# Attention of a macaron block: sums over e in four column groups of TensorE, then a projection in row groups

## Chip, cores, metric

The kernel runs on one core of one Trainium2 chip. The metric is the device time of one execution in microseconds. It is given as the median of three runs.

## What is computed

x has 32 sequences of 256 tokens with 128 features, float32, so 8192 tokens. Three layers follow each other, each with a residual and each fed by a layer norm without weights: half an FFN, an attention layer with a decaying state, half an FFN.

```
x = x + 0.5 * ffn(layernorm(x))
x = x + attn(layernorm(x))
x = x + 0.5 * ffn(layernorm(x))

ffn(x)  = gelu(x @ bin(w1).T + b1) @ bin(w2).T + b2      # 128 -> 512 -> 128, bin(w) = mean|w| * sign(w)
attn(x): q, k, v = x @ q_w.T, x @ k_w.T, x @ v_w.T       # 16 heads h of 8 features e (q, k) or f (v)
         lc   = sigmoid(tanh(x @ cs_w1.T + cs_b1) @ cs_w2.T + cs_b2)         # 128 -> 32 -> 16
         lam  = clip(sigmoid(decay) * (1 + 0.2 * lc), 0, 0.9995)             # one per token, h and e
         S[h,e,f](t) = lam[h,e](t) * S[h,e,f](t-1) + k[h,e](t) * v[h,f](t)   # a scan over the tokens
         y[h,f](t)   = sum over e of q[h,e](t) * S[h,e,f](t)
         return y @ o_w.T
```

## The kernel before

It is written with one program per engine and explicit semaphores. The tokens are cut into NB = 8 blocks of BLK = 1024 (HALVES are the two halves of 512). x stays in SBUF with tokens on partitions (x_res), and each layer adds its result to it. A block is normalised two blocks ahead, transposed by TensorE through the two-bank PSUM tensor `turn`, and kept with features on partitions. Every use of `turn` has a number (turn_ffn, turn_first, turn_attn, L63 to L78), and a use can be filled only when `turn_drained` has reached its number: the order of the uses is fixed by hand. In an attention block it is in, q, k, c1, v, out, c2. `work` (two buffers) and `acc` are the other PSUM tensors.

An FFN block has NJ = 4 parts j of 128 hidden features. TensorE makes a part (`hidden`, L749), ScalarE applies gelu (L415), and the result is split in a high and a low fp32r half: the high one on ScalarE (L424) or VectorE (L609), the low one on GpSimd (L283) or VectorE (L615). TensorE multiplies both halves (`down`, L760), and `turn_out` (L743) transposes the result for `add_result` (L586), in which VectorE adds it to x_res.

An attention block has E = 8 steps f, one for each feature f of v. In the states of step f the partitions are the 128 pairs (h, e).

- TensorE spreads v of feature f over e (`spread_v`, L818) into work[f % 2]. It may do so once the scan of step f-2 is done.
- VectorE multiplies by k (L666) and scans over the tokens (L683) into state[f % 4].
- GpSimd multiplies by q into qS[f % 4] (L301).
- TensorE sums over e and projects in one go, three steps later (`out_proj`, L826): acc += o_wT[:, f, :].T @ qS. The weights o_wT have 128 rows (h, e), equal over e, and 128 output features. Each f has two float32 matmuls of 512 columns, and each of those is two passes in the profile.
- At f = 3 ScalarE copies acc of the block before to yT (L377), and at f = 5 TensorE transposes yT (`turn_out`, L743, L703): eight transposes into `turn`. They wait for yT, and for the use before: v must be drained.

TensorE takes its work in the order written. In step f it issues spread_v(f), then the step's use of `turn` (in at 0, q, k, c1, v at 1 to 4), then out_proj(f - 3), then at f = 5 turn_out, and at f = 6 the c2 projection. VectorE also has an order by hand: in step 4 multiply, scan, then the low half of v (`split_v_lo`, L598 to L604, which drains use v); in step 5 multiply, scan, then `add_result` of the use out (L589); statistics of the next norm in steps 0 to 3. In the last attention block there is no v, and out waits for the use in.

The decay network (`project` on TensorE L807, on ScalarE L446) is laid out so that its results lie on all 128 partitions. c1: cs_w1 is repeated four times, the result is 128 x 1024 (four equal copies of 32 features). ScalarE applies tanh over 1024 columns (L464) and rounds (L467), and GpSimd makes the low half (`split_c1_lo`, L260, L267). c2: one fp32r pass for each half of the tokens.

`blocks` (L193) and `blocks_landed` (L205) write the eight blocks as block 0, a hardware loop of two iterations over two blocks each (blocks 1 to 4), and blocks 5 to 7 unrolled. Inside the loop, addresses and semaphore counts are computed from the loop register.

```
                    if f >= LAG:
                        out_proj(n, f - LAG)
                    elif not first:
                        out_proj(n - 1, f - LAG + E)

                    if f == 5:
                        turn_out(turn_attn(n, "out", last), NB + n - 1, 1 - par)
```

Of the kernel before, what the change touches and what calls it, by code (L numbers as in the profile page):

```python
# [27 lines left out]
P = 128  # L28
# [5 lines left out]
def macaron(nc, x, q_w, k_w, v_w, o_w, cs_w1, cs_b1, cs_w2, cs_b2, decay, w1, b1, w2, b2, out):  # L34
# [11 lines left out]
    assert REP == 4  # L46
# [32 lines left out]
    with ExitStack() as ctx:  # L79
# [29 lines left out]
        c1 = c2  # L109
        c1_parts = xT_lo[:, 0, :]  # L110
# [25 lines left out]
        cs_w2_parts = sb("cs_w2_parts", [P, REP, DH], F32R)  # L136
        cs_w1T = sb("cs_w1T", [P, P])
        cs_w2T = sb("cs_w2T", [P, P], F32R)
# [7 lines left out]
        pick = qS[:, 3, :].rearrange("p (f c) -> p f c", f=E)  # L146
        pick_v = sb("pick_v", [P, E // 2, P], F32R)
        o_wT = sb("o_wT", [P, E, D])
# [30 lines left out]
        w2_hi_done = sem("w2_hi_done")  # L179
        w2_lo_done = sem("w2_lo_done")  # L180
        c1_hi_done = sem("c1_hi_done")
        c1_lo_done = sem("c1_lo_done")
# [10 lines left out]
        def blocks(eng, body):  # L193

            body(0, 0, True, False)
            with eng.Fori(0, (NB - 4) // 2) as i:
                body(i * 2 + 1, 1, False, False)  # L200
                body(i * 2 + 2, 0, False, False)
            for n in range(NB - 3, NB):
                body(n, n % 2, False, n == NB - 1)

        def blocks_landed(eng, body):  # L205

            eng.wait_ge(x_load[0], 16 * 2)
            body(0, 0, True, False)
            with eng.Fori(0, (NB - 4) // 2) as i:
                for half in (0, 1):  # L210

                    eng.wait_ge(x_load[1 - half], 16 * (i + 2 + half))
                    body(i * 2 + 1 + half, 1 - half, False, False)
            for n in range(NB - 3, NB):
                if n + 2 < NB:
                    eng.wait_ge(x_load[n % 2], 16 * ((n + 2) // 2 + 1))
                body(n, n % 2, False, n == NB - 1)
# [23 lines left out]
        def _(pool):  # L241
# [18 lines left out]
            def split_c1_lo(m, before, count):  # L260

                pool.wait_ge(before, count)
                pool.wait_ge(c1_hi_done, m + 1)
                nc.gpsimd.tensor_tensor(c1_parts[P // 2:P, :], c1[P // 2:P, :], c1_parts[P // 2:P, :].bitcast(F32),  # L267
                                        ALU.subtract).then_inc(c1_lo_done, 1)
                pool.wait_ge(c1_lo_done, m + 1)

            inverse_std(0, 0)
            pool.wait_ge(w2_hi_done, REP // 2)
            for a in range(1, REP, 2):
                nc.gpsimd.tensor_tensor(cs_w2_parts[:, a, :], cs_w2_sb[:], cs_w2_parts[:, a - 1, :].bitcast(F32),
                                        ALU.subtract).then_inc(w2_lo_done, 1)
            inverse_std(1, 1)

            def ffn(phase):
# [8 lines left out]
                blocks(pool, body)  # L287
# [17 lines left out]
            split_c1_lo(0, pool_lo_done, NB * (NJ - 1))  # L305
            blocks(pool, attn)
# [4 lines left out]
        def _(act):  # L311
# [15 lines left out]
            def prep_ffn():  # L327
# [14 lines left out]
                for a in range(0, REP, 2):  # L342
                    nc.scalar.copy(cs_w2_parts[:, a, :], cs_w2_sb[:]).then_inc(w2_hi_done, 1)
# [18 lines left out]
            def prep_out():  # L362
                act.wait_ge(prep_pe, 3)
                nc.scalar.copy(o_wT[:].rearrange("p a b -> p (a b)"), acc[:]).then_inc(prep_act, 1)
                act.wait_ge(prep_dve, PREP_DVE)
# [41 lines left out]
            def ffn(phase):  # L407
# [29 lines left out]
                else:  # L437
                    blocks(act, body)
# [7 lines left out]
            def project(what, use, par, n):  # L446
# [253 lines left out]
        def _(pe):  # L700
# [106 lines left out]
            def project(what, use, m=0):  # L807

                pe.wait_ge(turn_drained, use)
                if what == "c2":  # L810
                    pe.wait_ge(c1_lo_done, m + 1)
# [86 lines left out]
```

## Time and profile before

| | |
|---|---|
| three runs | 560.76 us (median), 559.35 and 563.83 us |
| span of the profiled execution | 558.3 us |
| first FFN, attention, second FFN in it | 115 us, 296 us, 110 us, roughly |
| mean granted TensorE clock | 0.942 of full speed |

The profile was taken in one execution. The page gives its span, from the first to the last instruction, and no separate total; the median of the runs is 2.5 us above that span. Engines in the rows: PE is TensorE's matmuls, PEld its weight loads, DVE VectorE, ACT ScalarE, POOL GpSimd. The start of an instruction is in us from the start of the span, then its duration. A group "x4" in a timeline is four instructions in a row, with the time from the start of the first to the end of the last. What stands in brackets is the engine's idle time before it and what ended it.

### The profile page before, as it was taken

How to read it: one execution, taken by the hardware profiler on the slowest of the kernel's cores; microseconds unless marked ns; L12 is line 12 of the kernel's file. 1: busy time of each engine (PE TensorE's matmuls, PEld its weight loads, DVE VectorE, ACT ScalarE, POOL GpSimd, SP SyncE). 2: the span in 40 equal slices, each digit the busy share in tenths (PEclk: the TensorE clock that was granted, in tenths of full speed). 3: DMA queues.
4: the chain of work that ended last, by engine and by line, in shares of the span. 5: the costliest groups of instructions: out<-in, count | busy, mean ns of one | idle time of the engine just before them, and what ended most of it. 6: DMA issues, size and time to landing. Idle time of an engine off the chain costs nothing. (4 is left out here: it accounts for less than half of the span.)

```text
span 558.3 us, 5230 instructions
## 1 busy us (share of the span) xinstructions
PE 421.4 (75%) x1455; PEld 247.0 (44%) x1455; DVE 502.5 (90%) x702; ACT 272.8 (49%) x342; POOL 330.4 (59%) x177
## 2 busy tenths in 40 slices
PE   2787887777778878878788788687957867677794
PEld 2565665554325333334343333342523345555572
DVE  6699999985799999999999999999999489999963
ACT  3867667765434333432343334323402166777782
POOL 2466666663267485585674855756747465666662
PEclk9979889999798989989989999999788888999998
DMA  8400000000000000000000000000000000111122
GB/s 220 144 2 0 0 0 1 1 0 1 1 0 0 1 1 0 0 0 0 0 0 0 0 2 0 0 1 0 0 1 1 1 0 0 39 38 38 38 76 75
DMA packets 18756, 9.50 MB, mean 17 GB/s; under 512 B 1068, under 2 KB 18608, under 8 KB 18736
## 3 DMA queue, kind: packets, MB, share of 16 engines
q1 hardware_dynamic: 16640, 8.39, 5.3%
q10 hardware_dynamic: 2096, 0.87, 0.6%
q8 instruction: 9, 0.15, 0.1%
q14 instruction: 11, 0.09, 0.1%
HBM read 5.07 MB, written 4.19 MB: 17 GB/s over the span
## 5 line engine op out<-in xcount | busy, mean ns | idle before, releaser
L301 POOL TENSOR_TENSOR qS<-qT,state 128x1024 f32<-128x1024 f32 x64 | 151.3, 2364 | 120.0 <-DVE state L683 100.9
L283 POOL TENSOR_TENSOR gelu_lo<-state,gelu_hi 128x1024 fp32r<-128x1024 f32 x48 | 115.8, 2414 | 65.0 <-ACT gelu_hi L424 34.8
L683 DVE TENSOR_TENSOR_SCAN state<-lam,work 128x1024 f32<-128x1024 f32 x64 | 146.1, 2282 | 3.2 <-DVE lam L659 0.7
L832 PE MATMUL acc<-qS,o_wT 128*128 128x512 f32 x256 | 132.4, 643 | 2.6 <-POOL qS L301 2.6
L415 ACT ACTIVATE state<-work,b_sb,alpha 128x1024 f32<-128x1024 f32 x64 | 77.3, 1209 | 23.8 <-PE work L757 23.5
L666 DVE TENSOR_TENSOR work<-work,kT 128x1024 f32<-128x1024 f32 x64 | 77.6, 1212 | 0.3
L832 PEld LDWEIGHTS acc<-qS,o_wT 128*128 128x128 f32 x256 | 52.0, 206 | 56.8 <-issue 47.9
L822 PE MATMUL work<-v_parts,pick_v 128*128 128x512 f32 x128 | 48.9, 465 | 33.5 <-DVE state L683 32.9
L403 ACT ACTIVATE xn<-x_res,neg_mean_rstd,rstd 128x128 f32 (+1 forms) x92 | 37.8, 483 | 69.7 <-POOL neg_mean_rstd L257 69.7
L703 PE MATMUL turn<-ident,yT 128*128 128x128 f32 x192 | 30.3, 309 | 49.8 <-DVE v_parts L602 24.9
L575 DVE TENSOR_SCALAR xn<-x_res,neg_mean,rstd 128x128 f32<-128x128 f32 (+1 forms) x100 | 56.1, 628 | 10.0 <-POOL rstd L254 10.0
L770 PE MATMUL acc<-gelu_hi,sign2T 128*128 128x512 f32 x128 | 57.2, 447 | 7.4 <-DVE gelu_lo L615 5.3
L756 PE MATMUL work<-xT_hi,sign1T 128*128 128x512 f32 x128 | 55.6, 434 | 6.3 <-DVE xT_lo L595 5.1
L609 DVE CAST gelu_hi<-state 128x1024 fp32r<-128x1024 f32 x32 | 42.2, 1318 | 13.7 <-ACT state L415 13.7
L822 PEld LDWEIGHTS work<-v_parts,pick_v 128*128 128x128 f32 x128 | 21.0, 200 | 72.6 <-DVE state L683 68.5
L757 PE MATMUL work<-xT_lo,sign1T 128*128 128x512 f32 x128 | 53.1, 415 | 0.0
L703 PEld LDWEIGHTS turn<-ident,yT 128*128 128x128 f32 x192 | 24.2, 157 | 62.9 <-issue 25.9
L771 PE MATMUL acc<-gelu_lo,sign2T 128*128 128x512 f32 x128 | 51.7, 404 | 0.0
L254 POOL TENSOR_TENSOR rstd<-var_eps,minus_half 128x8 f32<-128x8 f32 x24 | 39.3, 1639 | 19.1 <-DVE var_eps L564 19.1
L542 DVE BATCH_NORM_STATS2 bn<-x_res 128x6 f32<-128x128 f32 (+1 forms) x192 | 40.0, 277 | 2.4 <-DMA x_res<-in_L_attn_x 2.4
L703 PE MATMUL turn<-ident,xn 128*128 128x128 f32 x192 | 27.7, 291 | 14.0 <-DVE x_res L589 13.2
L589 DVE TENSOR_TENSOR x_res<-x_res,turn 128x1024 f32 (+1 forms) x24 | 28.9, 1206 | 8.9 <-PE turn L703 8.9
(86 smaller groups left out, 558.6 us busy)
## 6 DMA issues: line engine op xcount, KB each, us to landing
x_res<-in_L_attn_x SPq DMA_DIRECT2D x8, 512.0 KB, 4.8
out<-x_res SPq DMA_DIRECT2D x8, 512.0 KB, 3.2
qS<-in_L_ffn_w ACTq DMA_DIRECT2D x2, 256.0 KB
state<-in_L_attn_q_w ACTq DMA_DIRECT2D x1, 64.0 KB
state<-in_L_attn_k_w ACTq DMA_DIRECT2D x1, 64.0 KB
state<-in_L_attn_v_w ACTq DMA_DIRECT2D x1, 64.0 KB
state<-in_L_attn_o_w ACTq DMA_DIRECT2D x1, 64.0 KB
cs_w_sb<-in_L_attn_cs_w ACTq DMA_DIRECT2D x1, 64.0 KB
```

What stands on the lines that cost most here:

```text
L283: nc.gpsimd.tensor_tensor(gelu_lo[:, j, :], gelu[:, j, :], gelu_hi[:, j, :].bitcast(F32), ALU.subtract).then_inc(pool_lo_done, 1)
L301: nc.gpsimd.tensor_tensor(qS[:, f % NP, :], qT[:, par, :], state[:, f % NP, :], ALU.mult).then_inc(qS_done, 1)
L415: nc.scalar.activation(gelu[:, j, :], work[:, j % 2, :], ACT.Gelu, bias=b1_sb[:, j:j + 1], scale=alpha1[:, j:j + 1]).then_inc(work_drained, 1)
L575: ins = nc.vector.tensor_scalar(xn[:, par, t, :], x_res[:, tile(n, t), :], neg_mean[:, par, t:t + 1], rstd[:, par, t:t + 1], ALU.add, ALU. ...
L666: nc.vector.tensor_tensor(work[:, f % 2, :], work[:, f % 2, :], kT[:, par, :], ALU.mult).then_inc(kv_done, 1)
L683: nc.vector.tensor_tensor_scan(state[:, f % NP, :], lam[:, par, :], work[:, f % 2, :], 0.0, ALU.mult, ALU.add).then_inc(work_drained, 1)
L703: ins = nc.tensor.transpose(dst[:, t * P:(t + 1) * P], src_of(t), ident[:])
L756: nc.tensor.matmul(work[:, j % 2, half], w, xT_hi[:, par, half], start=True, stop=False)
L757: ins = nc.tensor.matmul(work[:, j % 2, half], w, xT_lo[:, par, half], start=False, stop=True)
L770: nc.tensor.matmul(acc[:, half], w, gelu_hi[:, j, half], start=(j == 0), stop=False)
L822: ins = nc.tensor.matmul(work[:, f % 2, half], pick_v[:, f % (E // 2), :], v_parts[:, par, f // (E // 2), half], start=True, stop=True)
L832: ins = nc.tensor.matmul(acc[:, half], o_wT[:, f, :], qS[:, f % NP, half], start=(f == 0), stop=(f == E - 1))
```

## The change

- **Sum over e first.** `sum_heads` takes the place of the old `out_proj` at every step f. Its weights `sum_e` have 128 rows (h, e) and 32 columns, of which 16 are used for even and 16 for odd f. It runs four matmuls of 256 tokens, one for each group of 32 output partitions (column groups). acc then holds, on partitions 32g to 32g+31, the token quarter g: y of two features f times 16 heads, for each pair i of features in its own 256 columns.
- **Then the projection.** The new `out_proj`, at f = 5 where `turn_out` was, takes yT as the stationary operand and o_wT (32 rows per quarter) as the moving one, so that the tokens come out on partitions and no transpose is left. It is 32 float32 matmuls with 32 rows and 128 columns. Quarters 0 and 2 come in turns, then, after a semaphore (`pair_done`) that waits for all of them, quarters 1 and 3. The first block of the second FFN also has it, for the last attention block. `turn_out` stays for FFN results.
- **Decay network in groups.** c1 is four column-group matmuls of 256 tokens, the tanh is over 256 columns, and the rounding and the low half go. c2 is four row-group float32 matmuls of 256 columns, also in two pairs with a semaphore.
- **Preparation.** o_wT is half as large (four matmuls in place of eight, a copy of 512 columns in place of 1024), cs_w2 is copied four times on ScalarE in place of two times there and two times on GpSimd, and the selection matrices are made by one memset, two reductions and four copies in place of eight copies.
- **Unrolled.** All blocks are written out, with no loop.

```diff
+            def sum_heads(n, f):
                 pe.wait_ge(qS_done, n * E + f + 1)
                 if f == 0:
                     pe.wait_ge(yT_done, 2 * (NB + n))
-                for half in HALVES:
-                    ins = nc.tensor.matmul(acc[:, half], o_wT[:, f, :], qS[:, f % NP, half],
-                                           start=(f == 0), stop=(f == E - 1))
+                i, a = divmod(f, 2)
+                for g in range(REP):
+                    ins = nc.tensor.matmul(acc[g * DH:(g + 1) * DH, i * QTR:(i + 1) * QTR], sum_e[:, a, :],
+                                           qS[:, f % NP, g * QTR:(g + 1) * QTR], start=(a == 0), stop=(a == 1))
                 ins.then_inc(qS_used, 1)
+
+            def out_proj(use, g, par, pairs):
+                pe.wait_ge(yT_done, 2 * (g + 1))
+                pe.wait_ge(turn_drained, use)
+                for low in (0, 1):
+                    if low == 1:
+                        pe.wait_ge(pair_done, pairs + 1)
+                    for t in range(2):
+                        for i in range(E // 2):
+                            for q in (low, low + 2):
+                                rows = slice(q * DH, (q + 1) * DH)
+                                col = i * QTR + t * P
+                                ins = nc.tensor.matmul(turn[:, (2 * q + t) * P:(2 * q + t + 1) * P],
+                                                       yT[rows, par, col:col + P], o_wT[rows, i, :],
+                                                       start=(i == 0), stop=(i == E // 2 - 1))
+                    ins.then_inc(pair_done if low == 0 else turn_filled, 1)
...
                     if f == 5:
-                        turn_out(turn_attn(n, "out", last), NB + n - 1, 1 - par)
+                        if first:
+                            turn_out(turn_attn(n, "out", last), NB + n - 1, 1 - par)
+                        else:
+                            out_proj(turn_attn(n, "out", last), NB + n - 1, 1 - par, 2 * n)
...
-            def project(what, use, m=0):
+            def project(what, use, pairs=0):
                 pe.wait_ge(turn_drained, use)
+                if what == "c1":
+                    for g in range(REP):
+                        ins = nc.tensor.matmul(turn[g * DH:(g + 1) * DH, 0:QTR], cs_w1T[:, 0:DH],
+                                               xT[:, g * QTR:(g + 1) * QTR], start=True, stop=True)
+                elif what == "c2":
+                    for g in (0, 2, 1, 3):
+                        rows = slice(g * DH, (g + 1) * DH)
+                        if g == 1:
+                            pe.wait_ge(pair_done, pairs + 1)
+                        ins = nc.tensor.matmul(turn[:, g * QTR:(g + 1) * QTR], cs_w2T[rows, :], c1[rows, :],
+                                               start=True, stop=True)
+                        if g == 2:
+                            ins.then_inc(pair_done, 1)
...
-                    nc.scalar.activation(c1[:], turn[:], ACT.Tanh, bias=cs_b1_sb[:, 0:1]
+                    nc.scalar.activation(c1, turn[:, 0:QTR], ACT.Tanh, bias=cs_b1_sb[:, 0:1]
                                          ).then_inc(turn_drained, 1)
-                    act.wait_ge(turn_drained, use + 1)
-                    nc.scalar.copy(c1_parts, c1[:]).then_inc(c1_hi_done, 1)
...
-                    if f == 5 and not last:
-                        split_c1_lo(n + 1, qS_done, n * E + f)
...
-        def blocks(eng, body):
-            body(0, 0, True, False)
-            with eng.Fori(0, (NB - 4) // 2) as i:
-                body(i * 2 + 1, 1, False, False)
-                body(i * 2 + 2, 0, False, False)
-            for n in range(NB - 3, NB):
-                body(n, n % 2, False, n == NB - 1)
+        def blocks(body):
+            for n in range(NB):
+                body(n, n % 2, n == 0, n == NB - 1)
```

## Rows read from the trace of the kernel before

**Rows 1.** The page, part 1: busy time, share of the span, instructions of each engine.

```profile
PE 421.4 (75%) x1455; PEld 247.0 (44%) x1455; DVE 502.5 (90%) x702; ACT 272.8 (49%) x342; POOL 330.4 (59%) x177
```
**Rows 2.** Windows by stage: length, each engine's busy us, granted clock, DMA share, GB/s.

```profile
23.50:138.00 114.50, 88.17 (x372) 62.73 (x372) 102.22 (x198) 78.88 (x88) 73.53 (x41) 0.94 0.00 1
...
143.70:439.50 295.80, 232.52 (x626) 110.50 (x625) 291.14 (x279) 100.60 (x135) 179.52 (x86) 0.94 0.00 0
...
448.40:558.30 109.90, 79.48 (x364) 58.41 (x364) 92.31 (x160) 72.71 (x80) 67.14 (x36) 0.95 0.13 39
```
**Rows 3.** Groups of instructions by line: count, busy us, mean ns, idle before.

```profile
L832 PE MATMUL acc<-qS,o_wT 128*128 128x512 f32 x256 | 132.4, 643 | 2.6 <-POOL qS L301 2.6
...
L267 POOL TENSOR_TENSOR xT_lo<-c,xT_lo 64x1024 fp32r<-64x1024 f32 x8 | 18.9, 2360 | 8.1 <-ACT xT_lo L467 7.2 <-POOL qS L301 0.6
```
**Rows 4.** Timeline, attention block 2, f = 4 to 6: start us, duration, engine, line.

```profile
200.69 1.88 PE L832 MATMUL acc<-qS,o_wT 128*128 128x512 f32 x4
...
203.54 2.46 DVE L602 TENSOR_TENSOR v_parts<-turn,v_parts 64x1024 fp32r<-64x1024 f32 x2
...
206.06 1.55 PE L703 MATMUL turn<-ident,yT 128*128 128x128 f32 x8 [3.49 <-DVE v_parts L602]
...
207.26 1.20 PE L822 MATMUL work<-v_parts,pick_v 128*128 128x512 f32 x2
...
209.50 1.20 DVE L589 TENSOR_TENSOR x_res<-x_res,turn 128x1024 f32 x1
...
210.83 0.72 PE L815 MATMUL turn<-xT_lo,cs_w2T 128*128 128x512 f32 x2
```
**Rows 5.** Windows in the same block, before and after TensorE's restart.

```profile
202.60:206.05 3.45, 0.00 (x0) 0.00 (x0) 3.37 (x4) 1.51 (x4) 3.37 (x3) 1.00 0.00 0
...
206.60:209.90 3.30, 3.30 (x10) 2.13 (x8) 3.27 (x3) 1.13 (x3) 2.61 (x3) 0.50 0.00 0
```
**Rows 6.** Timeline of TensorE alone: the start, and attention block 6.

```profile
18.32 1.95 PE L727 MATMUL acc<-projT,qS 128*128 128x128 f32 x16
...
392.12 1.94 PE L703 MATMUL turn<-ident,yT 128*128 128x128 f32 x8 [3.65 <-DVE v_parts L602]
```
**Rows 7.** Timeline: last attention block, then first block of the second FFN.

```profile
424.90 3.51 PE L832 MATMUL acc<-qS,o_wT 128*128 128x512 f32 x4
...
431.20 1.20 DVE L589 TENSOR_TENSOR x_res<-x_res,turn 128x1024 f32<-128x1024 f32 x1
...
454.65 1.06 PE L703 MATMUL turn<-ident,yT 128*128 128x128 f32 x8 [3.69 <-DVE xT_lo L595]
...
458.80 1.21 DVE L589 TENSOR_TENSOR x_res<-x_res,turn 128x1024 f32<-128x1024 f32 x1
```
**Rows 8.** Timeline: end of the weight preparation and the first gelu_hi of VectorE.

```profile
20.31 1.01 ACT L364 COPY o_wT<-acc 128x1024 f32<-128x1024 f32 x1 [0.51 <-PE acc L727]
...
23.48 1.80 DVE L609 CAST gelu_hi<-state 128x1024 fp32r<-128x1024 f32 x1 [3.89 <-ACT state L415]
```
**Rows 9.** Timeline: between the first FFN and attention.

```profile
131.77 1.98 PE L815 MATMUL turn<-xT,cs_w1T 128*128 128x512 f32 x4 [0.38 <-DVE x_res L589]
...
133.79 1.11 ACT L464 ACTIVATE c<-turn,cs_b_sb 128x1024 f32<-128x1024 f32 x1 [3.77 <-PE turn L815]
...
134.96 1.98 PE L815 MATMUL turn<-xT,v_wT 128*128 128x512 f32 x4 [0.26 <-ACT c L464]
```
**Rows 10.** Timeline of VectorE: a looped and an unrolled attention block.

```profile
270.87 1.51 DVE L564 SCALAR_TENSOR_TENSOR var_eps<-var_eps,diff 128x8 f32<-128x8 f32 x1
...
345.17 1.43 DVE L564 SCALAR_TENSOR_TENSOR var_eps<-var_eps,diff 128x8 f32<-128x8 f32 x1
```
**Rows 11.** Timeline of VectorE: three looped blocks of the second FFN.

```profile
469.54 3.69 DVE L575 TENSOR_SCALAR xn<-x_res,neg_mean,rstd 128x128 f32 x6 [0.60 <-POOL rstd L254]
...
483.83 3.72 DVE L575 TENSOR_SCALAR xn<-x_res,neg_mean,rstd 128x128 f32 x6 [0.60 <-POOL rstd L254]
...
497.51 3.72 DVE L575 TENSOR_SCALAR xn<-x_res,neg_mean,rstd 128x128 f32 x6 [0.59 <-POOL rstd L254]
```

More of the change, by code:

```diff
@@ L45, in macaron @@
     REP = P // DH
-    assert REP == 4
+    QTR = BLK // REP
+    assert REP == 4 and DH == 2 * HEADS
     LAG = 3
@@ L304, in _ @@
             ffn(0)
-            split_c1_lo(0, pool_lo_done, NB * (NJ - 1))
-            blocks(pool, attn)
+            blocks(attn)
             ffn(1)
@@ L341, in prep_ffn @@
                 act.wait_ge(w_attn_load, 16 * (N_LOADS - N_FFN_LOADS))
-                for a in range(0, REP, 2):
-                    nc.scalar.copy(cs_w2_parts[:, a, :], cs_w2_sb[:]).then_inc(w2_hi_done, 1)
+                for a in range(REP):
+                    nc.scalar.copy(cs_w2_rep[:, a, :], cs_w2_sb[:]).then_inc(w2_rep_done, 1)
                 act.wait_ge(prep_pe, 1)
@@ L363, in prep_out @@
                 act.wait_ge(prep_pe, 3)
-                nc.scalar.copy(o_wT[:].rearrange("p a b -> p (a b)"), acc[:]).then_inc(prep_act, 1)
+                nc.scalar.copy(o_wT[:].rearrange("p a b -> p (a b)"), acc[:, 0:E // 2 * D]).then_inc(prep_act, 1)
                 act.wait_ge(prep_dve, PREP_DVE)
@@ L437, in ffn @@
                 else:
-                    blocks(act, body)
+                    blocks(body)
                 if phase == 0:
@@ L495, in _ @@
             ffn(0)
-            blocks(act, attn)
+            blocks(attn)
             result_attn(1, NB * E)
@@ L693, in _ @@
             decay_of(0, 0, 0)
-            blocks(dve, attn)
-            blocks(dve, ffn(1))
+            blocks(attn)
+            blocks(ffn(1))
             add_result(TURN_LAST, NB - 1)
@@ L725, in prep_out @@
                 pe.wait_ge(prep_dve, PICKS)
-                for f in range(E):
-                    ins = nc.tensor.matmul(acc[:, f * P:(f + 1) * P], pick[:, f, :], projT[:, 3, :],
+                for i in range(E // 2):
+                    ins = nc.tensor.matmul(acc[:, i * P:(i + 1) * P], pick[:, i, :], projT[:, 3, :],
                                            start=True, stop=True)
@@ L798, in body @@
                             down(phase, n - 1, j - DOWN_LAG + NJ, False)
-                        if j == NJ - 1 and not (phase == 0 and first):
+                        if j == NJ - 1 and phase == 1 and first:
+                            out_proj(turn_ffn(phase, n, "out"), 2 * phase * NB + n - 1, 1 - par, 2 * NB - 1)
+                        elif j == NJ - 1 and not first:
                             turn_out(turn_ffn(phase, n, "out"), 2 * phase * NB + n - 1, 1 - par)
-                blocks(pe, body)
+                blocks(body)
                 for m, j in enumerate(range(NJ - DOWN_LAG, NJ)):
@@ L805, in ffn @@
                         project(("c1", "v", "c2")[m], turn_first(("c1", "v", "c2")[m]))
-            def project(what, use, m=0):
+            def project(what, use, pairs=0):
                 pe.wait_ge(turn_drained, use)
-                if what == "c2":
-                    pe.wait_ge(c1_lo_done, m + 1)
-                w, src = {"q": (projT[:, 0, :], xT), "k": (projT[:, 1, :], xT), "v": (v_wT[:], xT),
-                          "c1": (cs_w1T[:], xT), "c2": (cs_w2T[:], c1_parts)}[what]
-                for half in HALVES:
-                    ins = nc.tensor.matmul(turn[:, half], w, src[:, half], start=True, stop=True)
+                if what == "c1":
[12 more added lines that the diff above has]
+                else:
+                    w = {"q": projT[:, 0, :], "k": projT[:, 1, :], "v": v_wT[:]}[what]
+                    for half in HALVES:
+                        ins = nc.tensor.matmul(turn[:, half], w, xT[:, half], start=True, stop=True)
                 ins.then_inc(turn_filled, 1)
@@ L861, in _ @@
             ffn(0)
-            blocks(pe, attn)
+            blocks(attn)
             for f in range(E - LAG, E):
-                out_proj(NB - 1, f)
+                sum_heads(NB - 1, f)
             ffn(1)
@@ L869 @@
 N_LOADS, N_FFN_LOADS = 13, 4
-PICKS = 8
+PICKS = 1 + 2 + 4
 SIGNS = PICKS + 4 + 2
```

64 lines of the change are left out of this document (25 added, 39 removed).

## The prediction

> **What bounds the kernel now.** I read the page first, for the engines' shares: VectorE is busy 90% of the span, TensorE 75%, GpSimd 59% [rows 1]. Such shares are averages, so the windows by stage came next. In attention VectorE is busy 291.1 of 295.8 us, 98%; TensorE 232.5 us, GpSimd 179.5 us and ScalarE 100.6 us have room [rows 2]. In each FFN VectorE is busy 102.2 of 114.5 us and 92.3 of 109.9 us, beside GpSimd and ScalarE [rows 2]. So attention, over half of the time, is one unbroken string of VectorE instructions. What the change takes from TensorE, ScalarE and GpSimd there is worth nothing by itself; what it may do is make VectorE wait. The view that decides is therefore the timeline around the place where VectorE takes a result from TensorE: step f = 5, where `out` is produced.
>
> In block 2 VectorE finishes the low half of v at 206.0 (203.54 + 2.46). Only then is `turn` free, and TensorE begins the transposes at 206.06, after 3.49 us idle. VectorE meanwhile runs the multiply and the scan of step 5 and adds the result at 209.50, with no wait [rows 4]. The time that TensorE has from start to need is 209.50 - 206.06 = 3.44 us. The transposes use 1.55 us of it, so 1.9 us are spare.
>
> **The change, part by part.**
>
> *The new out_proj, in blocks 1 to 6.* It stands at the same place, behind the same wait. It has 4 quarters x 2 x 4 = 32 float32 matmuls of 128 columns. A float32 matmul is two passes: the old o_wT preparation, eight matmuls, is 16 records [rows 6]. So there are 64 passes in place of eight transposes. Those 16 passes took 1.95 us at the full clock; taking off the last one's own tail of about 0.2 us, a pass costs 0.107 to 0.11 us. Eight 128-column transposes at the low clock took 1.94 us [rows 6], which is 0.21 to 0.22 each, double. Two things are unknown: the clock, and whether the two quarters that alternate run beside each other.
>
> The clock: in this block TensorE had 3.45 us without any work at clock 1.00, and the clock then fell to 0.50, the 1.2 GHz level, for 3.30 us [rows 5]. In block 6 all eight transposes already ran at that level [rows 6]. The idle time is longer after the change: the last work before it is out_proj(2), 1.88 us [rows 4], whose successor takes no more, and only if the column groups do not overlap does it take the same. So the start is nearly sure to be at the low level.
>
> Overlap: no row shows two matmuls at once, so the bounds are one and two at a time. The ends are: 64 x 0.107 / 2 = 3.4 us (two at a time, 2.4 GHz); 64 x 0.107 = 6.8 us (one at a time at 2.4 GHz, or two at a time at 1.2 GHz); 64 x 0.213 = 13.7 us (one at a time, 1.2 GHz). I take 6.8 us: it is the 16-pass row scaled, and what a low clock with two at a time gives as well. Add 0.2 us for the hold between the pairs (the first pair must drain) and 0.2 us for the last drain: 7.2 us. VectorE then waits 7.2 - 3.44 = 3.8 us in each of six blocks: 22.8 us. Nothing hides it, since its next multiply needs `spread_v(6)`, which stands behind out_proj in TensorE's order (it started at 207.26, directly after the transposes, [rows 4]), and takes about as long as the add.
>
> The Trainium skill, "TensorEngine Tiling (Array Packing)", Key Properties, says that tiles work independently, so different row groups can load and multiply in parallel. By it two at a time is right, and the sum would be 3.4 us at the high and 6.8 us at the low level. The same section says that a change of tiling mode drains the engine; by it a few tenths are added at each switch between full, column and row mode, which the spare time of TensorE elsewhere covers.
>
> *The last attention block.* Here out does not wait for v. TensorE came to it only after out_proj(2), 424.90 to 428.4 at the low clock, and VectorE needed it at 431.20 [rows 7]. The column-group sums have 8 passes of 256 columns in place of 4 of 512, so between the same time and half of it: out_proj starts between 426 and 428. From 427: 427 + 7.2 - 431.2 = 3.0 us of wait (1.5 to 4.5).
>
> *The first block of the second FFN.* The transposes began at 454.65, VectorE added at 458.80 [rows 7], 4.15 us later: 7.2 - 4.15 = 3.0 us late. Part comes back, as VectorE's conversions next to it wait for GpSimd, which goes on meanwhile. I take 2 us (0 to 4).
>
> *sum_heads.* The old out_proj has 256 passes in 132.4 us of busy time [rows 3]. The new one takes between half and all of it, on an engine that is not the bound. Value 0. What it costs if its cover goes: it makes the clock fall more often, which is in the range above. GpSimd, busy 179.5 of 295.8 us [rows 2], may get its qS buffers back earlier, which is worth 0 for the same reason.
>
> *c1 and c2 inside attention.* c1 becomes shorter on TensorE and ScalarE, and GpSimd loses eight low halves of 2.36 us [rows 3]; all of it lies beside VectorE, 0. c2 was two passes, 0.72 us [rows 4]. It becomes 8 passes of 256 columns, 0.213 us each at 2.4 GHz: 0.9 to 1.7 us, 1.7 to 3.4 at 1.2 GHz. spread_v(7) is queued behind it, and VectorE wants that a multiply and a scan (3.4 us) later: 0, at worst 1 us a block. VectorE's lam needs c2 only in the next block.
>
> *Between the first FFN and attention* this chain is open. c1 ran from 131.77, tanh from 133.79 for 1.11 us, v from 134.96 [rows 9]. c1 with a quarter of the columns on ScalarE ends some 0.7 us earlier there, without its wide matmuls 1 us earlier on TensorE: v starts 1.6 us earlier. c2 takes back 0.9 us. Net -0.7 us (-1.5 to +0.5).
>
> *Preparation.* Eight passes fewer, 8 x 0.107 = 0.9 us, of which 0.5 us lies before ScalarE is free; the copy of o_wT (1.01 us) halves; two small copies are added (0.2 us). VectorE's first gelu_hi at 23.48, which waited 3.89 us for ScalarE [rows 8], comes 0.7 us earlier (0 to -1.2).
>
> *Unrolling.* In looped attention blocks VectorE's L564 takes 1.51 us, in unrolled ones 1.43 us [rows 10]: it waits for GpSimd's running instruction, which starts a little later in the loop. Three such places (L551, L564, L656) in four looped blocks: 12 x 0.08 = -1.0 us. In the FFN one looped block takes 14.29 us (469.54 to 483.83) and the next looped one 13.68 us [rows 11], so the difference is not the loop's: 0, at best 4 x 0.6 = -2.4 us. More instruction fetching: DMA is idle in attention (share 0.00, [rows 2]), so 0, at worst 3 us.
>
> *Sum.* 22.8 + 3.0 + 2.0 - 0.7 - 0.7 - 1.0 = +25.4 us. The span of the profiled execution goes from 558.3 to about 584; the median of the runs lies 2.5 us above the span, so 560.8 + 25.4 = 586 us.
>
> **Rivals.**
>
> *A. One at a time, clock low at first.* After the restart the low level lasted 3.30 us [rows 5]: 15 passes, then 49 x 0.107 = 5.2 us; with drains 8.9 us. Wait 5.5 us x 6 = 33, 4.7 in the last block, 4 in the FFN, -2.4: +39, 600 us. For it: no row shows any overlap, and the two passes of one float32 matmul, same rows, cannot overlap each other.
>
> *B. One at a time and the clock stays low throughout.* 13.7 + 0.4 = 14.1 us, wait 10.7 x 6 = 64, 12 and 10 us at the ends: +84, 645 us. For it: small matmuls on a quarter of the array, and a less busy TensorE in all of attention. Against: a busy stretch brought the clock back in block 2, and it was 1.00 after 209.9.
>
> *C. The other side: out stays hidden.* If two at a time and the full clock hold together, out_proj takes 3.4 + 0.4 = 3.8 us and is 0.3 us late in six blocks. It decides at 3.44 us. Then 2.0 - 2.4 - (0 to 2.4) remain: 558 to 561 us, not slower. For it: 1.9 us are spare today. Against: seven out steps with idle time ahead, of which the two shown here both met the low level.
>
> *D. The groups do nothing.* If column groups do not overlap at all, sum_heads costs TensorE what it did. It changes only the last block by 1 us. It is part of the range.
>
> The Trainium skill, "TensorE: Matmul & The Clock Gate", Part 3, Measured speedup, gives 3.07 times for four row groups at 512 columns. By it two groups would come close to twice, which speaks for the forecast and for C against A.
>
> **How the numbers follow.** Forecast 0.50 (out_proj 5.5 to 8 us, so 574 to 592 us), A 0.22, B 0.08, C 0.20. A measurement here tells about 1% from no change. C is split: 0.07 faster by over 1% (it also needs the FFN's 2.4 us and more), 0.13 within 1%. The others, 0.80, are slower by over 1%. The range leaves out B above and the faster part of C below: 560 to 608 us. The forecast's own range is 574 to 592.
>
> **What would show it.** Right: VectorE idle before L589 in attention, released by TensorE's new out_proj, 3 to 5 us in each of blocks 1 to 6; 64 passes of 128 columns in about 7 us there, at clock 0.50 in their first part; TensorE's busy share in attention well down and VectorE's down to about 90%; GpSimd without L267. Wrong: no idle time before L589 (C); out_proj over 8.5 us (A, B); VectorE waiting at its multiplies for spread_v in steps other than 6 and 7, which would mean that the mode switches or the low clock reach further than I priced.

## The result

The changed kernel takes 598.17 us (median; 598.01 to 599.77), the kernel before 560.06 us in the same comparison. The ratio is 1.066, with an interval of 1.062 to 1.070: 38 us slower. The prediction was 586 us, with 574 to 592 us for the forecast itself and 560 to 608 us with rivals A and most of C in it. The profiled execution of the changed kernel has a span of 596.4 us, against 558.3 us.

The page after, parts 1 and 2 (beside [rows 1]), and the window of attention (beside [rows 2]; its columns are the same):

```profile
PE 430.2 (72%) x2231; PEld 265.3 (44%) x2231; DVE 499.1 (84%) x701; ACT 258.2 (43%) x336; POOL 310.5 (52%) x167
...
PEclk9989999987859758668678578579565677999998
```

```profile
142.00:470.00 328.00, 239.93 (x1335) 127.36 (x1333) 288.64 (x278) 88.07 (x129) 160.68 (x79) 0.71 0.00 1
```

TensorE has about as much busy time as before, 430 us against 421, at a mean clock of 0.71 in attention where it was 0.94 (a digit of PEclk is the mean of a slice of 15 us, in which the clock can be at both levels). So its share of attention fell only from 79% to 73%. VectorE's work in attention is what it was, 288.6 us against 291.1, but the stage is 328.0 us long and not 295.8, and its share fell from 98% to 88%. So VectorE waits. Its list of waits says for whom (total us, times, longest):

```profile
DVE x_res L557 <- PE turn L830: 31.3, 8, 4.2
...
DVE gelu_hi L577 <- ACT state L380: 16.0, 4, 9.0
...
DVE work L634 <- PE work L803: 6.1, 7, 1.0
```

31.3 us are the new out_proj ahead of `add_result` (now L557), 6.1 us are `spread_v` ahead of the multiply (now L634), and gelu_hi waits 16.0 us where it waited 13.7. The timeline of block 2 (the second of the eight, as in [rows 4]; the blocks are counted from 1 from here on, so that the prediction's blocks 1 to 6 are blocks 2 to 7) shows both of the first:

```profile
202.07 2.46 DVE L570 TENSOR_TENSOR v_parts<-turn,v_parts 64x1024 fp32r<-64x1024 f32 x2
...
204.67 7.63 PE L830 MATMUL turn<-o_wT,yT 32*128 32x128 f32 x64 [4.79 <-DVE v_parts L570]
...
212.23 1.22 PE L803 MATMUL work<-v_parts,pick_v 128*128 128x512 f32 x2
212.35 1.22 DVE L557 TENSOR_TENSOR x_res<-x_res,turn 128x1024 f32<-128x1024 f32 x1 [4.17 <-PE turn L830]
...
214.39 2.51 PE L789 MATMUL turn<-c,cs_w2T 32*128 32x256 f32 x8
...
216.84 1.22 PE L803 MATMUL work<-v_parts,pick_v 128*128 128x512 f32 x2
...
218.09 1.23 DVE L634 TENSOR_TENSOR work<-work,kT 128x1024 f32<-128x1024 f32 x1 [0.98 <-PE work L803]
```

TensorE again starts when VectorE has drained v (202.07 + 2.46), but its work lasts 7.63 us and not 1.55. The add begins at 212.35, 4.17 us after the scan. The second wait is a step later: c2 takes 2.51 us, spread_v(7) comes behind it at 216.84, and the multiply begins at 218.09 after 0.98 us. All six such blocks repeat both waits to within 0.01 us. The windows around it say why everything is long (the third number from the end of a line is the granted clock; the last line is the kernel before, behind the windows of [rows 5]):

```profile
204.67:208.10 3.43, 3.43 (x32) 3.43 (x32) 3.33 (x2) 1.39 (x4) 0.48 (x1) 0.50 0.00 0
208.10:212.30 4.20, 4.14 (x37) 3.62 (x35) 0.08 (x1) 0.00 (x0) 2.35 (x1) 0.50 0.00 0
212.30:216.80 4.50, 4.43 (x18) 1.64 (x18) 4.35 (x3) 0.00 (x0) 0.00 (x0) 0.50 0.00 0
216.80:220.00 3.20, 3.20 (x14) 1.43 (x13) 2.11 (x3) 2.35 (x2) 2.36 (x1) 0.50 0.03 5
```

```profile
209.90:221.00 11.10, 10.50 (x34) 5.32 (x33) 10.79 (x13) 4.14 (x4) 6.96 (x3) 1.00 0.00 0
```

TensorE is busy all the time from 204.67 on and stays at 0.50, its 1.2 GHz level, for over 15 us. Before, it fell to that level for 3.3 us only [rows 5] and was at 1.00 from 209.90 on, ahead of c2 at 210.83. The group table has the column groups in it as well:

```profile
L830 PE MATMUL turn<-o_wT,yT 32*128 32x128 f32 x512 | 60.5, 426 | 32.9 <-DVE v_parts L570 28.7 <-DVE xT_lo L563 3.7
...
L814 PE MATMUL acc<-qS,sum_e 128*32 128x256 f32 x512 | 52.3, 491 | 5.8 <-POOL qS L267 5.0 <-ACT yT L345 0.8
```

A step's sum is now 8 passes of L814 in 0.64 us at the high level and 1.08 at the low one (a timeline shows it in such groups), where the old out_proj took 1.88 us at the high level [rows 4] for as many columns in all: the column groups do run beside each other. But this saving lies beside VectorE and is worth nothing.

In the second FFN the new out_proj is 3.47 us late (add at 496.14), and the gelu of the next block, queued behind it at the low clock, is late again. From VectorE's norm of one block to that of the next it takes 19.4 us (489.00 to 508.40). The same stretch took 14.35 us before (from 455.19 to the 469.54 of [rows 11]):

```profile
489.00 3.67 DVE L543 TENSOR_SCALAR xn<-x_res,neg_mean,rstd 128x128 f32<-128x128 f32 x6 [0.68 <-POOL rstd L237]
496.14 1.22 DVE L557 TENSOR_TENSOR x_res<-x_res,turn 128x1024 f32<-128x1024 f32 x1 [3.47 <-PE turn L830]
...
502.47 0.96 DVE L577 CAST gelu_hi<-state 128x1024 fp32r<-128x1024 f32 x1 [3.25 <-ACT state L380]
...
508.40 3.71 DVE L543 TENSOR_SCALAR xn<-x_res,neg_mean,rstd 128x128 f32<-128x128 f32 x6 [0.68 <-POOL rstd L237]
```

What was gained stands in the first gelu_hi, at 22.39 us and not 23.48 [rows 8], and in the first lam of attention: 142.12 us, and 143.72 us before.

```profile
22.39 1.81 DVE L577 CAST gelu_hi<-state 128x1024 fp32r<-128x1024 f32 x1 [2.84 <-ACT state L380]
```

```profile
142.12 0.69 DVE L624 TENSOR_SCALAR lam<-c 128x1024 f32<-128x1024 f32 x1 [4.31 <-ACT c L435]
```

The same instruction in the kernel before:

```profile
143.72 0.69 DVE L656 TENSOR_SCALAR lam<-c 128x1024 f32<-128x1024 f32 x1 [3.24 <-ACT c L472]
```

The sum of it: -1.6 us up to lam; six blocks 5.3 us longer each (42.55 us from one lam to the next, 37.25 before), +32.0; +0.3 us in the first block and +3.1 from the last lam to the first gelu_hi of the second FFN; +4.3 us from there to the end. That is 38.1 us, the difference of the two spans.

### The profile page after: what moved, and what is told of

Its sections match the earlier page's. It is cut to its first block and busy times, and to the rows that moved or that the text cites. A ratio compares the mean times of both kernels' runs of the same rounds, so it can differ in the third digit from the quotient of the medians.

```text
span 596.4 us, 6089 instructions
## 1 busy us (share of the span) xinstructions
PE 430.2 (72%) x2231; PEld 265.3 (44%) x2231; DVE 499.1 (84%) x701; ACT 258.2 (43%) x336; POOL 310.5 (52%) x167
## 5 line engine op out<-in xcount | busy, mean ns | idle before, releaser
L803 PE MATMUL work<-v_parts,pick_v 128*128 128x512 f32 x128 | 63.3, 586 | 51.7 <-DVE state L651 51.7
L830 PE MATMUL turn<-o_wT,yT 32*128 32x128 f32 x512 | 60.5, 426 | 32.9 <-DVE v_parts L570 28.7
L634 DVE TENSOR_TENSOR work<-work,kT 128x1024 f32<-128x1024 f32 x64 | 77.8, 1216 | 6.4 <-PE work L803 6.1
L830 PEld LDWEIGHTS turn<-o_wT,yT 32*128 32x128 f32 x512 | 56.0, 325 | 39.2 <-issue 36.3
L543 DVE TENSOR_SCALAR xn<-x_res,neg_mean,rstd 128x128 f32<-128x128 f32 x100 | 56.1, 629 | 11.0 <-POOL rstd L237 11.0
L803 PEld LDWEIGHTS work<-v_parts,pick_v 128*128 128x128 f32 x128 | 26.0, 253 | 86.7 <-DVE state L651 69.2
L557 DVE TENSOR_TENSOR x_res<-x_res,turn 128x1024 f32<-128x1024 f32 x24 | 29.2, 1215 | 41.5 <-PE turn L830 31.3
L368 ACT ACTIVATE xn<-x_res,neg_mean_rstd,rstd 128x128 f32<-128x128 f32 x92 | 37.8, 482 | 59.8 <-POOL neg_mean_rstd L240 59.7
L814 PE MATMUL acc<-qS,sum_e 128*32 128x256 f32 x512 | 52.3, 491 | 5.8 <-POOL qS L267 5.0
L237 POOL TENSOR_TENSOR rstd<-var_eps,minus_half 128x8 f32<-128x8 f32 x24 | 39.7, 1652 | 22.8 <-DVE var_eps L532 22.8
L510 DVE BATCH_NORM_STATS2 bn<-x_res 128x6 f32<-128x128 f32 x192 | 40.0, 278 | 2.1 <-DMA x_res<-in_L_attn_x 2.1
L432 ACT ACTIVATE c<-turn,cs_b_half 128x1024 f32<-128x1024 f32 x8 | 8.9, 1113 | 73.1 <-PE turn L789 73.1
```

The source lines that it names most:

```text
L543: ins = nc.vector.tensor_scalar(xn[:, par, t, :], x_res[:, tile(n, t), :], neg_mean[:, par, t:t + 1], rstd[:, par, t:t + 1], ALU.add, ALU. ...
L634: nc.vector.tensor_tensor(work[:, f % 2, :], work[:, f % 2, :], kT[:, par, :], ALU.mult).then_inc(kv_done, 1)
L803: ins = nc.tensor.matmul(work[:, f % 2, half], pick_v[:, f % (E // 2), :], v_parts[:, par, f // (E // 2), half], start=True, stop=True)
L830: ins = nc.tensor.matmul(turn[:, (2 * q + t) * P:(2 * q + t + 1) * P], yT[rows, par, col:col + P], o_wT[rows, i, :], start=(i == 0), stop= ...
```

## Experiments

The theory after the result: VectorE's string is the bound, out_proj starts late and lasts 7.6 us because its 64 passes run two at a time at 1.2 GHz, and matmuls on 32 rows do not bring the clock back, so c2 and spread_v behind them are slow too. The main rival: a pass costs 0.11 us for another reason (issue, weight loads), whatever the clock and the order. The two give the same 7.6 us, and have to be told apart by the order and by the clock.

### e1_unroll_only

The kernel before, with all blocks written out.

```diff
-            with eng.Fori(0, (NB - 4) // 2) as i:
-                body(i * 2 + 1, 1, False, False)
-                body(i * 2 + 2, 0, False, False)
+            for n in range(NB):
+                body(n, n % 2, n == 0, n == NB - 1)
```

> The kernel before with all blocks written out and nothing else changed. Theory (unrolling is worth next to nothing): 559 to 561 us, the waits of VectorE's L564 and L551 go from 1.51 to 1.43 us in four blocks, at most 1 us in all. Rival (unrolling carries part of the 38 us, by fetching instructions): 565 us or more, with idle time of VectorE or TensorE that nothing releases. Predicted ratio to before 0.998 to 1.000 against over 1.01.

Measured 560.04 us against 562.24 before, ratio 0.998 (0.995 to 1.000). The small instruction of [rows 10] (L564 there, L548 here) takes 1.43 us in all four blocks that were looped. In this run's profile six attention blocks, from lam to lam, are 0.4 us shorter in all. By the interval unrolling is worth 0 to 3 us; it costs nothing.

### e2_old_proj

The changed kernel with the old projection: both `sum_heads` and the new out_proj are gone, and the old sum and transposes are back.

```diff
-                for g in range(REP):
-                    ins = nc.tensor.matmul(acc[g * DH:(g + 1) * DH, i * QTR:(i + 1) * QTR], sum_e[:, a, :],
+                for half in HALVES:
+                    ins = nc.tensor.matmul(acc[:, half], o_wT[:, f, :], qS[:, f % NP, half],
...
-                            out_proj(turn_attn(n, "out", last), NB + n - 1, 1 - par, 2 * n)
+                        turn_out(turn_attn(n, "out", last), NB + n - 1, 1 - par)
```

> The changed kernel with the old out_proj (two wide matmuls per step, eight transposes in the out step) put back; decay network in groups and unrolling stay. Theory (the 38 us are the new projection in the out step and the low clock it leaves behind): 557 to 561 us, L557 without idle time. Rival (c2 in row groups costs by itself, about 1 us in each of seven blocks before VectorE's multiply of step 7): 564 to 567 us with idle time at L634.

Measured 560.69 us, ratio 0.998 (0.995 to 1.000). The whole of the 38 us goes with the new projection. c2 in row groups costs nothing by itself: at the clock that this kernel keeps (mean 0.939) it lasts 1.47 us, and VectorE waits at its multiply once, for 0.15 us. The rival falls.

### e3_no_alternation

The loops of out_proj turned round: one row group does its 16 passes, then the next one.

```diff
-                    for t in range(2):
-                        for i in range(E // 2):
-                            for q in (low, low + 2):
+                    for q in (low, low + 2):
+                        for t in range(2):
+                            for i in range(E // 2):
```

> The changed kernel with the loops of out_proj turned round: one row group does all its 16 passes before the next one starts, in place of two row groups in turns. Same matmuls, same count. Theory (two row groups run beside each other, a pass of 128 columns takes 0.213 us at 1.2 GHz): out_proj takes about 14 us, L557 waits 10 to 11 us in six blocks, 640 to 655 us. Rival (passes are bound by issue at 0.11 us each, nothing overlaps): out_proj stays at 7.6 us and the time at 598 us.

One execution, 642.33 us. Timeline of TensorE, block 2:

```profile
205.28 13.04 PE L830 MATMUL turn<-o_wT,yT 32*128 32x128 f32 x64 [4.36 <-DVE v_parts L570]
```

The same 64 passes in another order take 13.04 us and not 7.63: 0.2 us a pass, one at a time, at 1.2 GHz. So two row groups do overlap when they alternate, and a fixed price per pass is excluded. The Trainium skill, "TensorEngine Tiling (Array Packing)", Key Properties, says that different tiles can load weights and multiply in parallel; by this pair of runs the trace agrees, at 1.7 times for two groups.

### e5_half_proj

Half of out_proj's matmuls: two of the four groups of features are left out of the projection.

```diff
-                        for i in range(E // 2):
+                        for i in range(E // 4):
```

> The changed kernel with half of out_proj's matmuls: only two of the four groups of features are projected (32 passes and not 64), so that part of the attention result is left out. Theory (a pass costs 0.107 us here, two at a time at 1.2 GHz): out_proj lasts 3.8 to 4.2 us, the wait at L557 falls from 4.2 to 0.5 to 0.8 us, and the time to 572 to 577 us. Rival (the place costs a fixed amount, by switching the array between shapes and draining it): out_proj keeps over 5 us and the wait over 2 us.

One execution, 575.28 us.

```profile
204.81 4.21 PE L830 MATMUL turn<-o_wT,yT 32*128 32x128 f32 x32 [4.80 <-DVE v_parts L570]
```

32 passes less take 3.4 us off: 0.107 us each, and the rest that does not go with the passes is some 0.8 us (the hold between the pairs, the last drain and the switches between full array and row groups together; no run tells them apart). VectorE's wait falls to 0.8 us at most, but the wait of 0.98 us at the multiply stays, since c2 still runs at 2.51 us. The length of out_proj carries the first wait; c2 at the low clock, ahead of spread_v in the queue, carries the second.

### e4_warm

spread_v(5) is computed seven times over, to fill TensorE's idle time ahead of out_proj.

```diff
-                for half in HALVES:
+                for half in HALVES * (7 if f == 5 and n > 0 else 1):
```

> The changed kernel in which spread_v(5) is computed seven times over in blocks 1 to 7 (12 more wide matmuls of 512 columns, same result), so that TensorE is idle for about 1 us and not 4.8 us before out_proj. Theory (out_proj is long because TensorE is at 1.2 GHz, two passes at a time): with the clock kept high out_proj takes 3.8 to 5 us, VectorE's wait at L557 falls from 4.2 to between 0.4 and 1.5 us, and the wait of 0.98 us at L634 goes: 568 to 578 us. Rival (64 passes cost 0.11 us each whatever the clock, since they are bound by the issue of instructions or the loads of weights): out_proj stays at 7.0 to 7.6 us although the granted clock is 1.00, 590 to 598 us.

Measured 589.96 us, ratio 1.051 (1.048 to 1.054). Block 3 shows the half success, timeline and windows:

```profile
245.82 5.39 PE L830 MATMUL turn<-o_wT,yT 32*128 32x128 f32 x64 [2.02 <-DVE v_parts L570]
...
253.31 2.51 PE L789 MATMUL turn<-c,cs_w2T 32*128 32x256 f32 x8
```

```profile
246.00:247.00 1.00, 1.00 (x20) 1.00 (x21) 0.94 (x1) 1.00 (x4) 0.35 (x1) 1.00 0.08 16
...
248.00:249.00 1.00, 1.00 (x14) 1.00 (x16) 1.00 (x1) 0.00 (x0) 0.00 (x0) 0.76 0.00 0
249.00:250.00 1.00, 1.00 (x14) 1.00 (x12) 0.33 (x1) 0.00 (x0) 0.59 (x1) 0.50 0.00 0
```

Here out_proj started at the full clock, 2.02 us after TensorE's last work, and lasted 5.39 us; but the clock fell in the middle of it, and c2 behind it was at 2.51 us again. In the last block, where more work stood ahead of it, out_proj ran wholly at the full clock in 4.17 us; in the others it took 5.4 to 7.6 us. So the length does follow the clock, which the rival denied, but my number was missed: I had expected the clock to hold once it was high. In block 3, and in blocks 5 to 7 where out_proj took 6.1 us from the same start, it did not hold to its end, busy as TensorE was; in the last block it did.

### e11_full_rows

To separate the rows from the rest: e3_no_alternation, with each matmul on all 128 rows. It sums over the four quarters, so the attention result is another.

```diff
-                                                       yT[rows, par, col:col + P], o_wT[rows, i, :],
+                                                       yT[:, par, col:col + P], o_wT[:, i, :],
```

> The kernel of e3_no_alternation (16 passes of one quarter after the other) in which each matmul of out_proj takes all 128 rows and not the 32 of its quarter; the count and the columns are the same. It adds the four quarters together, so that the attention result is another one. Theory (matmuls on 32 rows do not bring the clock back, matmuls on 128 rows do): out_proj starts at 1.2 GHz, TensorE comes back to 2.4 GHz within it, and it lasts 8 to 11 us in place of 13.0 us; the time falls from 642 to between 605 and 630 us. Rival (the clock stays low whatever the rows, from the idle time ahead or from the short loads and matmuls as such): 13.0 us again, 640 us.

One execution, 612.04 us. Timeline and windows of block 2:

```profile
205.92 9.85 PE L830 MATMUL turn<-o_wT,yT 128*128 128x128 f32 x64 [4.79 <-DVE v_parts L570]
...
217.08 1.47 PE L789 MATMUL turn<-c,cs_w2T 32*128 32x256 f32 x8 [0.28 <-DVE x_res L557]
```

```profile
209.00:210.00 1.00, 1.00 (x7) 1.00 (x6) 0.42 (x1) 0.00 (x0) 0.50 (x1) 0.50 0.00 0
210.00:211.00 1.00, 1.00 (x9) 1.00 (x9) 0.00 (x0) 0.00 (x0) 1.00 (x1) 0.79 0.00 0
211.00:212.00 1.00, 0.94 (x9) 0.75 (x8) 0.00 (x0) 0.00 (x0) 0.86 (x1) 1.00 0.00 0
```

The count and the columns are those of e3, and so is the idle time ahead in most blocks (4.79 us; in block 2 it is 4.36 in e3); only the rows differ. The clock comes back 4.5 us after the start here, and at most 6.0 us after it in the other five blocks. out_proj lasts 9.85 us in this block and up to 10.55 in the others, where e3 has 13.04 in all six. c2 behind it takes 1.47 and not 2.51 us, and the wait at the multiply is gone. So here it is the 32 rows that leave TensorE at 1.2 GHz once it is there.

### e6_c2_later

spread_v(7) ahead of c2.

```diff
                     spread_v(n, f, par)
+                    if not last and f == 7:
+                        project("c2", turn_attn(n, "c2"), 2 * n + 1)
...
-                    if not last and f == 6:
-                        project("c2", turn_attn(n, "c2"), 2 * n + 1)
```

> The changed kernel with one order turned round on TensorE: spread_v(7) is issued ahead of the c2 projection and not behind it. Theory (the 0.98 us that VectorE waits at the multiply of step 7 is spread_v queued behind c2, 2.5 us long at 1.2 GHz, so it is a matter of order alone): that wait goes in all seven blocks, L557 keeps its 4.2 us, and the time falls by 6 to 7 us, to 591 to 593 us, ratio to before 1.055. Rival (TensorE as a whole is too slow in steps 6 and 7 at that clock): the wait moves to the multiply of the next step 0 or to lam, which needs c2, and the time stays at 597 to 599 us.

Measured 592.82 us, ratio 1.057 (1.052 to 1.063). VectorE's waits, all that concern attention:

```profile
DVE x_res L557 <- PE turn L830: 30.9, 8, 4.2
...
DVE lam L624 <- ACT c L435: 5.0, 1, 5.0
```

The wait at the multiply is gone in all blocks, the one for out_proj is as it was. A block takes 41.46 us from lam to lam in place of 42.55, which is 6.5 us for six; the medians differ by 5.3 us. So some 5 to 6 of the 38 us were the order of two items in TensorE's queue.

### e8_v_lo_pool_new_proj

If VectorE's string is all that counts, the low half of v (2.46 us a block) should leave it; GpSimd has the room of c1's low half. It also drains v earlier, so out_proj can start earlier. And it gives TensorE more to do: `spread_v` has four matmuls in place of two in every step.

```diff
-                    for a in (0, 1):
-                        nc.scalar.copy(v_parts[0:P // 2, par, a, :], turn[a * P // 2:(a + 1) * P // 2, :]
-                                       ).then_inc(v_hi_done, 1)
+                    nc.scalar.copy(v_parts[:, par, 0, :], turn[:]).then_inc(v_hi_done, 1)
+                    nc.scalar.copy(v_full[:], turn[:]).then_inc(turn_drained, 1)
...
+                nc.gpsimd.tensor_tensor(v_parts[:, m % 2, 1, :], v_full[:], v_parts[:, m % 2, 0, :].bitcast(F32),
+                                        ALU.subtract).then_inc(v_lo_done, 1)
...
-                    if f == 4 and not last:
-                        split_v_lo(1 - par, n + 2)
```

> The same move of the low half of v to GpSimd, in the changed kernel with its new out_proj. Now v is drained by ScalarE, some 4 us earlier than by VectorE, and out_proj can start then. Theory (out_proj is late because it starts late and lasts 7.6 us): its wait at L557 falls from 4.2 us to below 1.5 us, 2.46 us fall away as well, 6 x 2.7 + 7 x 2.46 = 33 us, of which the longer spread_v at 1.2 GHz behind out_proj (4 x 0.43 in place of 2 x 0.43 us) takes some back: 562 to 575 us. Rival (the low clock that out_proj leaves behind is what costs, wherever it stands): VectorE waits elsewhere, at L634 above all, and the time is 580 us or more.

Measured 546.84 us, ratio 0.973 (0.968 to 0.979): 51 us below the changed kernel, and below the kernel before. Both the theory's range and the rival's were far too high. Timeline of block 2, then of the last block:

```profile
195.02 4.17 PE L831 MATMUL turn<-o_wT,yT 32*128 32x128 f32 x64
...
200.21 1.19 DVE L568 TENSOR_TENSOR x_res<-x_res,turn 128x1024 f32<-128x1024 f32 x1
```

```profile
404.47 7.64 PE L831 MATMUL turn<-o_wT,yT 32*128 32x128 f32 x64
...
412.16 1.22 DVE L568 TENSOR_TENSOR x_res<-x_res,turn 128x1024 f32<-128x1024 f32 x1 [3.33 <-PE turn L831]
```

out_proj now starts at 195.02, close behind other work, at the full clock; it lasts 4.17 us and is done before the add needs it (200.21, no wait). A block takes 34.57 us from lam to lam in place of 42.55: 8.0 us less, of which 2.5 are the low half of v, 4.2 the wait for out_proj and 1.0 the wait at the multiply. The expectation had left the last one out and put the second at 2.7. So out_proj costs nothing when it starts early at the full clock, and c2 behind it is at 1.47 us as well. How much of the higher clock is due to the shorter idle time ahead (TensorE was without work for 4.79 us in the changed kernel) and how much to the additional matmuls of spread_v, this run does not tell apart. Only where the clock is low, in the last block and the second FFN, is out_proj still 7.6 us long, and the add 3.3 and 3.5 us late.

### e7_v_lo_pool_old_proj

The same move, with the old projection (the kernel of e2).

> The kernel of e2_old_proj (wide projection back, decay network in groups) with VectorE's low half of v (two instructions, 2.46 us a block) given to GpSimd, in the place that the low half of c1 has left; ScalarE copies v once more, spread_v has four matmuls and not two. Theory (in attention only VectorE's string of instructions counts, and TensorE has room for 0.94 us more a step-pair of matmuls): 2.46 us fall away in seven blocks, 17 us, less up to 2 us at the handoff: 541 to 547 us, ratio 0.965 to 0.975. Rival (TensorE and GpSimd become the bound when they take work over; before, TensorE was busy 232 of 296 us): VectorE waits at its multiply for spread_v or at its scan for GpSimd, 552 to 562 us.

Measured 541.07 us, ratio 0.966 (0.960 to 0.971), as expected: 3.5% below the kernel before, and the fastest here. The six blocks take 34.7 us each from lam to lam, 34.6 in e8. What e8 loses against it is 7.9 us from the last lam on, in the last block and the second FFN; up to the first lam e8 is 2.0 us ahead.

### e9_v_lo_pool_before

The same move in the kernel before, unrolled, with the old decay network: GpSimd keeps the low half of c1 as well.

> The kernel before, unrolled, with nothing of the change but with the low half of v on GpSimd (as in e7_v_lo_pool_old_proj); the low half of c1 stays on GpSimd too, and c2 is the old one. It tells whether the gain of e7 needs what the change freed on GpSimd and TensorE. Theory (it does not: GpSimd was busy 180 of 296 us in attention, and only VectorE's string counts): 541 to 545 us, ratio 0.965 to 0.975, as e7. Rival (GpSimd, with two more instructions of 2.36 us in a row in steps 5 and 6, frees the states late): VectorE waits at its scans, 548 to 556 us.

Measured 547.34 us, ratio 0.975 (0.969 to 0.980), between the two forecasts. By this the move does better with what the change freed, but not in the place that the rival named: no scan waits. Lam in e9, GpSimd beside it, then lam in e7:

```profile
213.07 1.92 DVE L643 TENSOR_SCALAR lam<-c 128x1024 f32<-128x1024 f32 x1
```

```profile
209.74 4.70 POOL L295 TENSOR_TENSOR qS<-qT,state 128x1024 f32<-128x1024 f32 x2
```

```profile
212.25 1.20 DVE L621 TENSOR_SCALAR lam<-c 128x1024 f32<-128x1024 f32 x1
```

GpSimd is late by one instruction and still at work until 214.44, and lam ends 0.55 us behind it, 0.7 us later than it would. In e7 GpSimd ends at 212.88, and lam 0.57 us behind it; that lam ends with GpSimd's instruction is read from such pairs, and no run tests it. The first lam waits 9.0 us, against 7.6 in e7, which adds 1.4 us. So the decay network in groups, worth nothing alone, is worth some 5 to 6 us (1%) beside this move; the two ratios' intervals overlap, so the size is rough.

## Why the prediction was right, and where it was short

The direction, the place and the first wait were right, and the time, 598.17 us, lies in the stated 560 to 608 us. It does not lie in the forecast's own 574 to 592. It comes next to rival A's 600 us, by chance: A had one pass at a time and a clock that comes back after 3.3 us, and e3 and the windows exclude both.

- **The bound and the place.** Right: VectorE's string in attention, and `add_result` behind out_proj at f = 5. e2 returns all of it.
- **out_proj's length.** Predicted 7.2 us, measured 7.63; wait predicted 3.8 us, measured 4.17 in six blocks. I had taken 6.8 us as the middle of three ends, and named two ways to it; e3, e4 and e8 show that it is the one with two at a time and the low clock. That the other way gives the same number was luck, as no row had told them apart. The passes were right (64 x 0.107); what was short is the part beside them, put at 0.4 us, where e5 shows 0.8. The prediction left the switches to row mode to TensorE's spare time, but here there is none, and they may be part of the 0.8. Term 22.8, measured 25.0 us.
- **c2.** This step failed in size. I wrote "0, at worst 1 us a block", and it was the worst case in each of six blocks: 0.98 us of wait and the overlap lost with it. Under it lay an assumption that was never priced: that the clock comes back within 3.3 us, as in block 2 of the kernel before [rows 5]. Rival B had the right fact (matmuls on a quarter of the array do not bring it back), but I had tied it to one pass at a time and to 645 us. (B's 12 us in the last block should have been 9.9, from 427 + 14.1 - 431.2; this moves B by 2 us.) Two at a time at the low clock was in the forecast for out_proj; that the clock then stays low for what stands behind it was in none of the cases. It is worth 6.5 us by the blocks of e6.
- **The last block.** 3.0 us predicted, 2.88 measured as the wait.
- **The second FFN.** 2 us predicted; the add was 3.5 us late and the stage 4.3 us longer than before. I let GpSimd's progress give a part back; instead gelu_hi of the next block waited 3.25 us as well (at 502.47), behind the matmuls of `hidden`, which stand after out_proj at the same low clock.
- **The handoff and the preparation.** -0.7 and -0.7 predicted; lam came 1.6 us earlier, 1.1 of them by the first gelu_hi.
- **Unrolling.** -1.0 predicted for attention; e1 shows 0.4 us there, and a ratio of 0.998 with an interval that reaches 1. I had also read the 14.29 against 13.68 us of two FFN blocks as not the loop's; in e1 the first of them takes 13.63 us. One profile of each does not settle whose it is.
- **sum_heads at 0.** The column groups overlap well, and it is worth nothing. The six blocks take 34.7 us each in e7, with the old sums, and 34.6 in e8, with the new ones, so also with VectorE relieved TensorE is not the bound.

Of the 12 us that the prediction was short, some 6 are c2 and spread_v, 2 to 3 each out_proj's length and the second FFN, and about 1 the small rest, half of it unrolling. Not tried: an alternation of all four row groups, since each pair shares the banks of `turn` with the other.

## What to carry to other kernels

Before an engine with room is relieved, find the instruction of the bound engine that takes its result, and compare the time from the last thing that the new work must wait for to the moment it is needed with the new work's length at the low clock. Here 3.4 us stood against 7.6; where it does not fit, change what it waits for: draining v on another engine moved the start by more than 4 us, and the same projection, which had cost 5.3 us a block, cost none in six of its eight places (with more matmuls in spread_v ahead of it, see e8). And in this kernel a relief of the side engines was worth something only once it was used to take work from the bound engine, as the free place on GpSimd was in e7.

## What the runs showed of the hardware

- Float32 matmuls on 32 rows, with TensorE busy throughout, did not bring the granted clock from 0.50 to 1.00 in 7.6 us, nor in the 13.0 us of e3; the same matmuls on 128 rows did after 4.5 to 6.0 us (six blocks of e11). In block 3 of e4 the clock fell within such a stretch, which had begun at 1.00; in six blocks of e8 it stayed at 1.00 for all of its 4.17 us.
- Two row groups overlapped when they alternated in the program, and not when one followed the other: 7.63 against 13.04 us for the same 64 passes of 128 columns, both at 0.50.
- Four column groups overlap although each float32 matmul is two passes: 8 passes of 256 columns and 32 outputs in 0.64 us, where 4 passes of 512 columns took 1.88 us, both at 1.00.
